# Routing weights multiplied on POOL, expert results added by DVE in whole batches

**Trace summary.** The page is one execution under the profiler, slowest core; times in us unless marked ns, Lnnn a source line. Parts: engine busy times, 40 slices in busy tenths (PEclk is TensorE's granted clock), DMA queues, the critical chain, the costliest instruction groups (busy, mean ns, idle before and its releaser), DMA issues.

```text
span 624.4 us, 17931 instructions
## 1 busy us (share of the span) xinstructions
PE 514.5 (82%) x4818; PEld 398.3 (64%) x4819; DVE 497.3 (80%) x1507; ACT 397.1 (64%) x938; POOL 347.8 (56%) x370
## 2 busy tenths in 40 slices
PE   1877887798788897646879999999999999498783
PEld 1555665556555655413768888888888887355553
DVE  2488887777777777768458999999999999468897
ACT  2776666666666664549356677666766774567671
POOL 5223777777777777777006766666666687400000
PEclk9999889978998989968899999999999999989998
DMA  8474555545554453534222332332233221269722
GB/s 259 153 214 148 172 177 179 170 166 171 172 170 167 166 185 120 170 96 132 71 52 84 90 85 86 84 92 83 81 91 91 80 80 54 70 217 301 241 80 68
DMA packets 86225, 83.82 MB, mean 134 GB/s; under 512 B 8412, under 2 KB 66418, under 8 KB 86194
## 3 DMA queue, kind: packets, MB, share of 16 engines
q1 hardware_dynamic: 77266, 65.78, 34.5%
q0 software_dynamic: 8928, 17.67, 8.3%
HBM read 52.73 MB, written 27.41 MB: 128 GB/s over the span
## 4 chain that ended last, share of the span: by engine, by line
PE 39%; POOL 17%; DVE 15%; issue 12%; ACT 7%; DMA 6%; SPq 1%; ACTq 1%; POOLq 0%; DVEq 0%
POOL expert_rows L439 13%; PE ps L1265 8%; PE ps L1249 5%; PE ps L1102 4%; PE ps L1251 4%; PE ps L1250 4%; PE ps L1268 4%; DVE x_all L980 3%; POOL rs L423 3%; DMA xcb<-xn_t 2%; PE ps L1070 2%; PE ps L1238 2%; ACT h_hi L541 2%; DVE work L644 2%; DMA adj_sb<-in_adj_dram 2%
## 5 line engine op out<-in xcount | busy, mean ns | idle before, releaser
L458 POOL DMA_INDIRECT expert_out<-y_sb,dest x142 | 148.9, 1049 | 93.5 <-issue 59.0
L439 POOL DMA_INDIRECT expert_rows<-xr,idx x128 | 136.9, 1070 | 59.1 <-issue 35.8
L605 ACT ACTIVATE adj_sb<-ps,b 128x256 f32<-128x256 f32 x284 | 111.5, 475 | 66.2 <-PE ps L1251 54.3
L1265 PE MATMUL ps<-w,h_hi 128*128 x568 | 97.4, 273 | 2.2 <-DVE h_lo L1002 1.4
L1002 DVE TENSOR_TENSOR h_lo<-adj_sb,h_hi 128x1024 f16<-128x1024 f32 x71 | 87.6, 1234 | 2.4
L1249 PE MATMUL ps<-xb,w 128*128 128x256 f16 x284 | 77.7, 274 | 4.0 <-ACT xb L614 1.0
L1268 PE MATMUL ps<-w,h_lo 128*128 x568 | 78.1, 219 | 0.0
L1250 PE MATMUL ps<-xb,w 128*128 128x256 f16 x284 | 77.4, 273 | 0.0
L1251 PE MATMUL ps<-xb,w 128*128 128x256 f16 x284 | 77.4, 273 | 0.0
L540 ACT ACTIVATE adj_sb<-ps,b 128x512 f32<-128x512 f32 x64 | 45.4, 709 | 34.3 <-PE ps L1197 30.3
L1129 PE MATMUL ps<-work 128*128 128x128 f32 x512 | 64.7, 287 | 1.6 <-issue 1.3
(11 more groups left out here) (165 smaller groups left out, 1209.5 us busy)
## 6 DMA issues: line engine op xcount, KB each, us to landing
adj_sb<-in_adj_dram SPq DMA_DIRECT2D x16, 1024.0 KB, 5.7
rows_sb<-expert_rows SPq DMA_DIRECT2D x71, 130.0 KB
work<-in_x_dram SPq DMA_DIRECT2D x32, 256.0 KB, 3.1
work<-expert_out SPq DMA_DIRECT2D x16, 512.0 KB, 4.8
x_all<-work SPq DMA_DIRECT2D x16, 256.0 KB, 3.9
xn_t<-xc SPq DMA_DIRECT2D x16, 256.0 KB, 6.0
xcb<-xn_t SPq DMA_DIRECT2D x16, 256.0 KB, 4.0
out_dram<-x_all SPq DMA_DIRECT2D x16, 256.0 KB, 2.2
```

Source lines behind the costliest of these rows:

```text
L439: pool.indirect_dma_start(rows, bass.IndirectOffsetOnAxis(ap=idx[:, p, j:j + 1], axis=0), xr[:, p, j % T].bitcast(I32), None).then_inc(sca ...
L458: pool.indirect_dma_start(ytok, bass.IndirectOffsetOnAxis(ap=dest[:, 2 * k + h:2 * k + h + 1], axis=0), y_sb[:, k % SAVES, h], None, bound ...
L605: last = act.activation(h_sb[:, q, c, 0:BLK], ps[:, 2 * q + c // 2, (c % 2) * BLK:(c % 2 + 1) * BLK], ACT.Gelu, bias=b1[:, bass.ds(e * FC ...
L1265: pe.matmul(ps[:, 4 + q, 2 * s * D:2 * (s + 1) * D], h_hi[:, q, c, s * P:(s + 1) * P], w, start=(c == 0 and s == 0), stop=False)
```

**Old kernel.**

| what | before |
|---|---|
| time, median of 3 runs | 626.15 us (624.53 to 626.33) |
| the profiled execution's own time | 626.19 us |
| its span in the profile | 624.4 us |
| mean granted TensorE clock | 0.941 |
| busy over the span: PE, DVE, ACT, POOL | 82%, 80%, 64%, 56% |
| 560 to 580 us: busy PE, DVE, ACT, POOL | 17.54, 17.57, 14.89, 0.00 us of 20 |
| 580 to 600 us | 16.42, 17.36, 14.18, 0.00 us of 20 |
| 600 to 612 us | 9.57, 11.41, 9.15, 0.00 us of 12 |

**Task.**

```python
x = x + _L0_gnn_ref(_layernorm(x, axis=-1), adj, ...)
...
shared = gelu(x @ W1s + b1s) @ W2s + b2s
rw = jax.nn.softmax(x @ Wr, axis=-1)
topw, topi = jax.lax.top_k(rw, K)                    # K = 2
topw = topw / jnp.sum(topw, axis=-1, keepdims=True)
mask = jnp.sum(jax.nn.one_hot(topi, E, dtype=topw.dtype) * topw[..., None], axis=-2)
h = gelu(jnp.einsum('bsd,edf->bsef', x, W1p) + b1p)
priv = jnp.einsum('bsef,efd->bsed', h, W2p) + b2p
routed = jnp.einsum('bsed,bse->bsd', priv, mask)
return shared + routed                               # added to x
```

**Change tried.** For each batch POOL waits for the load and multiplies its eight tiles of 128x128 by their weights, in place in the ring; it counts `weighted` up after each half. DVE waits for `weighted` and adds each half in one instruction of 128x512. The counts of `sh_add` go from eight to two for each batch.

```diff
             def y_in(b):
                 r = b % RING
                 if b >= RING:
-                    sp.wait_ge(sh_add, 2 * T * (b - RING + 1))
+                    sp.wait_ge(sh_add, 2 * (b - RING + 1))
...
             def out_to(b):
                 sp.wait_ge(sh_comb, b + 1)
-                sp.wait_ge(sh_add, 2 * T * (b + 1))
+                sp.wait_ge(sh_add, 2 * (b + 1))
...
+            def weigh(b):
+                r = b % RING
+                pool.wait_ge(gathered[r], 16 * (b // RING + 1))
+                for k in range(2):
+                    for t in range(T):
+                        last = pool.tensor_scalar(yg[:, r, t, 1 - k], yg[:, r, t, 1 - k], keep[:, b, k * T + t:k * T + t + 1], None, ALU.mult)
+                    last.then_inc(weighted, 1)
+
+            for b in range(NB):
+                weigh(b)
...
             def add_up(b):
                 r = b % RING
-                dve.wait_ge(gathered[r], 16 * (b // RING + 1))
                 for k in range(2):
+                    dve.wait_ge(weighted, 2 * b + k + 1)
                     if k == 1:
-                        dve.wait_ge(sh_add, 2 * T * b + T)
-                    for t in range(T):
-                        a = x2_all[:, b, t * D:(t + 1) * D]
-                        dve.scalar_tensor_tensor(out=a, in0=yg[:, r, t, 1 - k], scalar=keep[:, b, k * T + t:k * T + t + 1], in1=a,
-                                                 op0=ALU.mult, op1=ALU.add).then_inc(sh_add, 1)
+                        dve.wait_ge(sh_add, 2 * b + 1)
+                    a = x2_all[:, b].rearrange("p (t d) -> p t d", d=D)
+                    dve.tensor_tensor(a, a, yg[:, r, :, 1 - k], ALU.add).then_inc(sh_add, 1)
```

More of the change, by code:

```diff
@@ L190, in build @@
         xcb_in, out_saved, gathered = sem2("xcb_in"), sem("out_saved"), [sem(f"gathered{r}") for r in range(RING)]
-        sh_up, sh_h, sh_split, sh_down, sh_comb, sh_add = (
-            sem("sh_up"), sem("sh_h"), sem("sh_split"), sem("sh_down"), sem("sh_comb"), sem("sh_add"))
+        sh_up, sh_h, sh_split, sh_down, sh_comb, sh_add, weighted = (
+            sem("sh_up"), sem("sh_h"), sem("sh_split"), sem("sh_down"), sem("sh_comb"), sem("sh_add"), sem("weighted"))
         TABLES = 13
@@ L1053, in _ @@
                 if last or b < sum(len(adds(n)) for n in range(i)):
-                    dve.wait_ge(sh_add, 2 * T * (b + 1))
+                    dve.wait_ge(sh_add, 2 * (b + 1))
                 shared_out(b)
```

**After the run.** New time over old: 1.042, so slower.

The kernel became slower: 652.02 us (645.81 to 654.58) against 625.96 us, a ratio of 1.042 with a 95% interval of 1.0346 to 1.0493. That is 26 us more where 7 us less were forecast.

A forecast was written before the change was run, and what follows sets the result against it. The end was taken to follow a ring of DVE adds, store, loads and shared-block work. From 625.96 us, shorter adds save 8.1 us and about 1 us is given back for SBUF disturbance: 619.0 us, range 613.5 to 626.5.

The forecast's parts named there:

- DVE's whole adds save 8.1 us: After the expert stage, a batch takes 1.36 us against 2.26 us; two-batch groups save 5.4 us, last three batches 2.7 us.
- A POOL multiply costs what its cast of 128x128 costs: On idle POOL, eight multiplies take 2.3 us, all 128 take 38 us, against 79 us from 545 us on.
- POOL and DVE disturb each other for about 1 us: Behind the expert stage, about 1 us of the saving is given back, as an estimate, for disturbance on SBUF.
- POOL runs ahead of DVE as the loads land: In the last stage, POOL multiplies ahead as loads land; only batch 0 is late, in front of a long DVE idle.
- The strongest way to end slower: Multiply with a scalar per partition costs 0.7 us; 128 take 90 us from 546 us, about 641 us; slower: chance 0.16.

**Why the prediction was wrong.**

The main cause of the loss: POOL's 128 multiplies ran one behind the other for 101.6 us, from 538.3 to 639.9 us, and the end of the kernel hung on them. The last stage, from the issue of the last store of expert results to the end, had lasted 85.4 us and grew to 112.0 us. Of the 101.6 us, 74.2 us are the multiplies' own time (0.58 us from start to start) and 27.4 us are what 32 multiplies lost that began while DVE ran an instruction with two SBUF operands. Step by step:

- *DVE's whole adds save 8.1 us, at 0.68 us for each add of 128x512.* This held in the main, a little too high. With the adds changed and the multiplies left out, the kernel took 619.27 us against 625.21 us, 5.9 us less (interval 4 to 9 us), with 2.88 us for two batches where 2.72 us were reckoned.
- *A POOL multiply costs what its cast of 128x128 costs, 0.29 us, so all take 38 us (37.2 us by that row).* This step failed, by 37 us of POOL's time. A multiply took 0.60 us where nothing disturbed it. With a constant in place of the weight per partition it took 0.52 us, so the weight is only a small part; with 128x512 in one instruction by a constant it took 1.48 us, so by an estimate from these two sizes about 2.5 ns go to each element of a partition and 0.2 us to each instruction. The cast was a row of the right shape and of another operation; why it is the cheaper one, no run shows. The Trainium skill (GPSIMD Engine Reference, 8. Key points) calls DVE about twice as fast as GpSimd in elementwise work. By an estimate from that rule, and from the 340 ns that DVE's own 128x128 instruction on one f32 tensor with scalars per partition takes in the first stage of the kernel before, a multiply would take about 0.68 us; the trace has 0.60 us, nearer to that than to the cast.
- *POOL and DVE disturb each other for about 1 us.* This step failed by the largest factor: it was 27.4 us, and no row stood behind the 1 us. Ten multiplies ran into a split of 2.28 us, which subtracts one SBUF tensor from another, and lasted 2.72 to 2.92 us; 22 ran into an add and lasted 0.80 us. When the split took one operand from PSUM and kept its length, four multiplies passed during it, POOL's sum fell to 83.6 us and the kernel from 652.02 to 632.99 us. The Trainium skill (SBUF — State Buffer, Who interferes with whom) states that a DVE instruction with two SBUF inputs contends with a GpSimd instruction that reads SBUF, and one with a single SBUF input outside the 2-port modes does not; the trace agrees, with 2.92 us beside the one and 0.60 us beside the other.
- *POOL runs ahead of DVE as the loads land.* It followed from the two sizes and fell with them. POOL started on batch 0 and never got ahead for long: 30 of 32 adds waited for it, 47.8 us in all.
- *The strongest way to end slower: 0.7 us for a multiply, POOL ends the kernel, 641 us.* POOL did end the kernel, at 652 us, but for another reason. The mean was 101.6 / 128 = 0.79 us. The prediction blamed the weight per partition, which costs 0.08 us; the rest of the multiply's own cost and the standing still did it.

The loss needed both sizes. When POOL's sum was 68.2 us, with 32 multiplies of 128x512 by a constant and the standing still left in, it fitted into the stage and the kernel took 621.13 us in one run. At 83.6 us, with the splits' standing still taken away and the rest as changed, it took 632.99 us; at 101.6 us it took 652.02 us. So 19 us of the 26 go to the standing still beside the splits. The other 7 us were not taken apart by a run. With the splits' part away POOL still lost 83.6 - 74.2 = 9.4 us beside the adds, in a stage of 629.5 - 535.39 = 94.1 us; without these 9.4 us the stage would have lasted about 85 us, by estimate, as long as before. The multiplies' own 74 us had then used up what the adds gave.

**What to carry to other kernels.**

Before work goes to an idle engine, price the very operation there, from a row of that operation and not of a cheaper one, and compare the sum with the length of the stage it must fit into. Between POOL and DVE look also at where DVE's operands lie: DVE time with two SBUF operands can come on top of POOL's time (here a split of 2.28 us cost POOL 2.1 to 2.3 us, most adds of 0.8 us cost it 0.2 us), while DVE time with one operand in PSUM ran beside it. Here 74 us of multiplies and 27 us lost beside DVE had to fit, one after the other, into a stage of 85 us.

**What the runs showed of the hardware.**

- In the changed kernel a POOL multiply that began while DVE ran an instruction with two SBUF operands ended 0.39 to 0.47 us after that instruction: 2.92 us in place of 0.60 us beside a split of 2.28 us. The 31 that were already under way when such an instruction began kept their 0.60 us. The same in longer pieces: with multiplies of 128x512 by a constant, the one of 572.13 us took 1.49 us though a split began at 572.83 us, and the next, begun beside that split, took 2.88 us.
- DVE pays a little the other way. In the changed kernel an add of 128x512 that began 0.05 to 0.13 us after a multiply took 0.78 to 0.85 us, and 0.69 us at the end, when POOL had finished. Beside multiplies of 128x512 some adds took 1.03 to 1.10 us. A split took 2.28 to 2.29 us in the changed kernel, as without POOL's multiplies; beside multiplies of 128x128 by a constant six took 2.37 us, and beside those of 128x512 up to 2.70 us.
- A DVE instruction of 128x2048 or 128x512 with one operand in PSUM left POOL's multiplies at 0.60 us.
